# A decoder layer on eight cores: own rows rounded as columns and multiplied with a centred context, scales applied later

## The chip, the cores and the metric

The kernel runs on all eight cores of one Trainium2 chip, one copy of the program on each. The time is the device time in microseconds of the slowest core. In the traces PE is TensorE (PEld its weight load), DVE VectorE, ACT ScalarE, POOL GpSimd, SP the engine that issues the DMAs.

## What is computed

Input x is (4, 256, 256), a context of the same shape, and weights. With `_layernorm` without gain and bias:

```
x = x + attn(layernorm(x))            # 16 heads of 128, 4 key heads, window 128, rotary
xn = layernorm(x)
x = x + fp8(xn) @ fp8(ctx) + bias     # fp8(t): t * 448/max|t|, rounded to e4m3, times max|t|/448
h = layernorm(x)
logits = h @ router.T                 # 32 experts, softmax, the 4 largest, their shares sum to 1
x = x + sum_e share_e * (silu(h @ gate_e.T) * (h @ up_e.T)) @ down_e.T     # 96 wide
```

The largest value of fp8(xn) is taken over the whole tensor, so every core computes the attention of all four batches. Each core then finishes its own 128 rows.

## The kernel before, in words

Each engine has one instruction stream written out by hand; semaphores order them. Almost every float32 product is done as three products of rounded halves (`mm3`, L485: high·high, high·low, low·high). The high half is written by ACT, the low half by DVE or POOL.

**Attention.** There are 16 steps (4 batches by 4 key heads). A loop of turns on each engine interleaves the parts of neighbouring steps. Projections go through two PSUM banks, `proj_ps`, as a row of units: X is the transposition of a normed 128-row tile (L499), K a key, Q two query heads, V a value, A the spread of the context's maximum. Unit u may start on PE only when DVE has freed unit u-2, counted by `proj_free`. For a K or Q unit, ACT copies the swapped halves (`swap`, L819, L820) and then DVE multiplies by the cosine (L1066, L1069), which frees the bank. In turn 10 the unit X of batch 3, tile 1 (PE, L499) comes two units after Q of step 11, tile 1 (DVE, L1069). `maxima` (L1103, L1105) takes scores from PSUM, `pt_half` and `o_half` (L1043) write low halves of the transposed probabilities and of the head outputs, `rotate` (L1086) adds the sine part. POOL multiplies by the sine (L1488, L1492), writes `q_lo` (L1509) and divides the probabilities by their sums (L1519).

**Own rows.** In turn 9 DVE normalises the core's own rows for the second norm (`own_second_norm`, L1218) and adds the bias to them (L1229). POOL finishes the rounded context `ctx_q` in turn 8.

**After attention.** The maximum over all rows is spread by a transposition (L710). DVE scales and rounds the own rows (L1392 to L1401), PE transposes them (L718), DVE copies them from PSUM (L1404), PE multiplies with the context (L723), DVE forms the residual `x2` (L1409), its statistics and the centred rows `xc3` (L1411 to L1413), PE transposes those (L729), ACT and DVE write their halves (L1022, L1418), PE computes the logits (L778, L781) and then, in eight chunks of four experts, gate, up, the transposition of the hidden values (L752) and down (L763, L768). `keep_warm` (L704) puts products that nobody reads between them. The reciprocal standard deviation of the third norm is applied to the logits (L1424), inside Silu (L1012) and in the shares (L1433). POOL begins its remaining low halves of the experts' weights when the shares are ready.

## Time and profile before

| | us |
|---|---|
| runs | 307.78, 285.33, 286.21 (median 286.21) |
| profiled execution, its own time | 284.87 |
| its span on the slowest core | 283.1 |
| spans of the eight cores | 280.9 to 283.1 |
| busy: PE, DVE, ACT, POOL | 262.6, 241.0, 216.5, 191.9 |

In the profile a row of a timeline gives start, duration, engine, line, operation, output and inputs, and in brackets how long the engine had been idle and who ended that. The row of engine activity in 40 slices shows PE at nine tenths or more from slice 9 on, with two slices of nine tenths missing around 145 and 225 us.

### The profile page before, as it was taken

Reading aid. Unit: us, or ns where it says so; the run is one execution under the profiler, and the core shown is the slowest. Engines: PE = TensorE matmul, PEld = TensorE weight load, DVE = VectorE, ACT = ScalarE, POOL = GpSimd, SP = SyncE. Lnnn points to the kernel's source line nnn. Section 1 sums busy time; section 2 is a strip of 40 time slices with the busy share of each in tenths; the row PEclk is TensorE's granted clock in tenths of the full one; section 3 lists DMA queues with packets and bytes.
Section 4 is the critical chain, followed back from the end, with each engine's and each line's share of the span. In section 5 each row is a group of like instructions: output and inputs, shape, how many; then the busy total and the mean of one; then the engine's idle time right before and its main releaser. Section 6 shows DMA issues by size and latency. Waiting matters only on the chain.

```text
span 283.1 us, 5715 instructions; the slowest of 8 cores (280.9 to 283.1 us)
## 1 busy us (share of the span) xinstructions
PE 262.6 (93%) x1851; PEld 238.8 (84%) x1851; DVE 241.0 (85%) x650; ACT 216.5 (76%) x558; POOL 191.9 (68%) x159
## 2 busy tenths in 40 slices
PE   5587788999998999999979999999999989999996
PEld 2366577888998999899979998999999978779995
DVE  0659979999989899799999997989898685866983
ACT  1377699999999989697869896977978879148631
POOL 0048669856799895668778674669576849509970
PEclk9999999999999999999999999999999999999999
DMA  6876312000020000000008100000059000490000
GB/s 139 275 235 197 96 54 74 2 0 3 1 78 0 0 2 3 0 1 2 0 1 294 41 3 0 2 1 2 0 178 318 9 2 0 137 334 31 1 2 20
DMA packets 4781, 17.99 MB, mean 64 GB/s; under 512 B 912, under 2 KB 1808, under 8 KB 3600
## 3 DMA queue, kind: packets, MB, share of 16 engines
q1 hardware_dynamic: 4752, 17.63, 19.8%
q8 instruction: 15, 0.25, 0.3%
q14 instruction: 14, 0.11, 0.1%
HBM read 17.50 MB, written 0.13 MB: 62 GB/s over the span
## 4 chain that ended last, share of the span: by engine, by line
PE 67%; DVE 14%; ACT 10%; issue 5%; DMA 2%; POOL 0%; DVEq 0%; ACTq 0%; POOLq 0%
PE proj_ps L485 16%; PE acc_ps L485 10%; PE o_ps L485 10%; PE score_ps L485 6%; PE pt_ps L551 5%; PE score_ps L538 3%; PE gate_ps L485 3%; PE up_ps L485 3%; PE gate_ps L704 3%; ACT probs L860 3%; DVE q_rot L1086 2%; DMA x_res<-x_in 2%; PE acc L763 2%; DVE q_rot L1069 2%; ACT swap L819 2%
## 5 line engine op out<-in xcount | busy, mean ns | idle before, releaser
L860 ACT ACTIVATE probs<-probs,row_max 128x128 f32<-128x128 f32 (+1 forms) x128 | 57.2, 450 | 7.7 <-DVE row_max L1105 6.9
L1519 POOL TENSOR_TENSOR probs<-probs,row_inv 128x512 f32<-128x512 f32 (+1 forms) x32 | 47.9, 1499 | 9.0 <-DVE row_inv L1128 9.0
L1492 POOL TENSOR_TENSOR swap<-swap,sin_sb 128x512 f32<-128x512 f32 x32 | 46.2, 1445 | 8.5 <-ACT swap L820 8.4
L485 PE MATMUL proj_ps<-xnt_hi,proj_hi 128*128 128x256 f32 x160 | 47.7, 298 | 3.1 <-DVE q_rot L1069 1.1
L485 PE MATMUL proj_ps<-xnt_hi,proj_lo 128*128 128x256 f32 x160 | 45.2, 283 | 0.0
L485 PE MATMUL proj_ps<-xnt_lo,proj_hi 128*128 128x256 f32 x160 | 45.2, 282 | 0.0
L1086 DVE TENSOR_TENSOR q_rot<-q_rot,swap 128x512 f32<-128x512 f32 x32 | 40.3, 1259 | 0.1
L485 PEld LDWEIGHTS proj_ps<-xnt_hi,proj_hi 128*128 128x128 f32 x160 | 30.6, 192 | 5.5 <-DVE q_rot L1069 1.9
L485 PE MATMUL acc_ps<-out_hi,o_hi 128*128 128x256 f32 x120 | 33.8, 282 | 0.0
L485 PE MATMUL acc_ps<-out_lo,o_hi 128*128 128x256 f32 x120 | 33.5, 280 | 0.0
L485 PE MATMUL acc_ps<-out_hi,o_lo 128*128 128x256 f32 x120 | 33.5, 279 | 0.0
L1488 POOL TENSOR_TENSOR swap<-swap,sin_sb 128x256 f32<-128x256 f32 x16 | 13.2, 825 | 29.9 <-ACT swap L820 29.9
L1043 DVE TENSOR_TENSOR pt_lo<-pt_ps,pt_hi 128x512 fp32r<-128x512 f32 x48 | 32.6, 679 | 0.0
L1509 POOL TENSOR_TENSOR q_lo<-q_rot,q_hi 128x256 fp32r<-128x256 f32 x32 | 26.4, 827 | 7.6 <-ACT q_hi L850 7.5
L485 PEld LDWEIGHTS proj_ps<-xnt_lo,proj_hi 128*128 128x128 f32 x160 | 30.5, 191 | 0.4 <-issue 0.3
L485 PEld LDWEIGHTS proj_ps<-xnt_hi,proj_lo 128*128 128x128 f32 x160 | 30.5, 191 | 0.0
L551 PE MATMUL pt_ps<-ident,probs 128*128 128x128 f32 x192 | 28.7, 273 | 1.7 <-DVE pt_lo L1043 1.3
L819 ACT ACTIVATE swap<-proj_ps 64x512 f32<-64x512 f32 (+1 forms) x48 | 25.2, 524 | 6.4 <-PE proj_ps L485 5.3
L538 PE MATMUL score_ps<-k_rot,q_rot 128*128 128x128 f32 x128 | 25.1, 277 | 4.4 <-DVE row_max L1105 1.8
L551 PEld LDWEIGHTS pt_ps<-ident,probs 128*128 128x128 f32 x192 | 23.1, 140 | 6.3 <-issue 1.5
L872 ACT ACTIVATE pt_hi<-pt_ps 128x512 fp32r<-128x512 f32 x48 | 27.9, 586 | 0.0
L1105 DVE CUSTOM_DVE_ANT_0 probs<-score_ps,mask_sb 128x256 f32<-128x256 f32 x64 | 26.6, 416 | 0.0
(252 smaller groups left out, 819.7 us busy)
## 6 DMA issues: line engine op xcount, KB each, us to landing
raw_middle<-expert_in SPq DMA_DIRECT2D x3, 1152.0 KB, 12.6
raw_end<-expert_in SPq DMA_DIRECT2D x3, 1152.0 KB, 12.2
raw_early<-expert_in SPq DMA_DIRECT2D x2, 1152.0 KB, 9.4
stage<-wq_in SPq DMA_DIRECT2D x4, 512.0 KB, 4.7
stage<-wo_in SPq DMA_DIRECT2D x4, 512.0 KB, 4.4
x_res<-x_in SPq DMA_DIRECT2D x4, 256.0 KB, 6.0
ctx_raw<-ctx_in SPq DMA_DIRECT2D x1, 1024.0 KB, 8.8
stage<-wk_in SPq DMA_DIRECT2D x1, 512.0 KB, 7.5
```

Of the source, the lines that this page charges most:

```text
L485: last = nc.tensor.matmul(dst, a, b_, start=start and n == 0, stop=stop and n == 2, skip_group_check=skip)
L538: nc.tensor.matmul(bank[:, 0:W], q_rot[:, 0, s % 2, h, :], k_rot[:, s % 2, 0:W], start=True, stop=True)
L551: last = nc.tensor.transpose(pt_ps[:, m % 2, h * W:(h + 1) * W], probs[:, s % 2, h, c * W:(c + 1) * W], ident[:])
L819: nc.scalar.activation(swap[0:P // 2, j, 0:n], bank[P // 2:P, 0:n], ACT.Copy)
L860: last = nc.scalar.activation(p, p, ACT.Exp, bias=row_max[:, s % 2, h, blk:blk + 1], scale=-1.0, accum_out=row_sum[:, s % 2, h, blk:blk + 1])
L872: nc.scalar.activation(pt_hi[:, c, :], pt_ps[:, m % 2, :], ACT.Copy).then_inc(pt_hi_done, 1)
L1043: return nc.vector.tensor_tensor(dst, src, hi.bitcast(F32), ALU.subtract)
L1086: nc.vector.tensor_tensor(dst, dst, add, ALU.add).then_inc(rope_done, 1)
L1105: nc.vector.tensor_tensor_reduce(probs[:, s % 2, h, W:3 * W], bank[:, W:3 * W], mask_sb[:], -SCALE, 3e38, ALU.add, ALU.min, row_max[:, s % ...
L1492: nc.gpsimd.tensor_tensor(v, v, sin_sb[:].unsqueeze(1).to_broadcast([P, 2, T]), ALU.mult).then_inc(rope_sin, 1)
L1509: nc.gpsimd.tensor_tensor(q_lo[:, s % 2, hs, :], q_rot[:, 1, s % 2, hs, :], q_hi[:, s % 2, hs, :].bitcast(F32), ALU.subtract).then_inc(q_l ...
L1519: nc.gpsimd.tensor_tensor(p, p, inv, ALU.mult).then_inc(prob_norm, 1)
```

## The change

Most of what lay between the rounding and the third norm's columns is taken apart:

- In turn 9 DVE, after the bias, also computes the statistics of the biased own rows and centres them (`xc_own`). A new unit O in `proj_ps` transposes the normed and the centred own rows (PE, end of turn 12), and DVE copies both out of PSUM in turn 13 (`own_columns`).
- In turn 10 ACT centres the rows of the rounded context (`centre_ctx`, four activations).
- After the maximum, rounding is done on columns; its result `xqt` is float32 and goes straight to PE. The bank of the third norm's columns starts with the centred own rows times 1/scale (an identity product, L741) and adds the product of the centred context with `xqt` (four float32 products, L750). The old product for the residual follows (L757), with a bfloat16 copy that ACT writes.
- The columns are too large by a factor. It is put back with the reciprocal standard deviation in `third_scale` (POOL), which Exp, Silu and the shares use. The logits are compared before scaling.
- Gate of chunk 0 is split around the low half: its high parts run before the logits' low part.
- Of the `keep_warm` products after the maximum, 11 stand instead of 24. One 32 KB load (a bfloat16 identity) is gone.

```diff
+OWN_AFTER = 14
 WARM_START, WARM_NORMED, WARM_KEY = 3, 2, 1
 BRIDGE_KEY, BRIDGE_QUERY, BRIDGE_TURN, BRIDGE_PROBS, BRIDGE_ROWS, BRIDGE_SCORES = 1, 4, 4, 2, 2, 0
-WARM_ROWS, WARM_ROUND, WARM_CROSS, WARM_THIRD, WARM_ROUTER = 12, 12, 2, 8, 2
+WARM_ROWS, WARM_SCALED, WARM_ROUND, WARM_ROUTER = 12, 6, 4, 1
...
+        if s == OWN_AFTER:
+            units.append(("O", 0, 0))
...
+        ctx_c = sb(top, "ctx_c", [P, CC, C], F32)
+        minus_ctx_mean = sb(top, "minus_ctx_mean", [P, CC], F32)
+        inv_dq = sb(top, "inv_dq", [P, 1], F32)
+        third_scale = sb(top, "third_scale", [P, 1], F32)
...
+        xnt_own, xc_own = picked[:, 0, :], picked[:, 1, :]
...
+        xct_own = xn_own[:].rearrange("p (a n) -> p a n", a=CC)
...
-        logits_ps = small_ps[:, 0:E]
+        logits_ps = acc[:, 0:E]
...
+                def own_spread():
+
+                    unit = ("O", 0, 0)
+                    u = unit_no[unit]
+                    wait(pe, proj_free, u - 1)
+                    pe.wait_ge(own_centred, 1)
+                    for n, src in enumerate((xn_own, xc_own)):
+                        for cc in range(CC):
+                            cols = slice(n * C + cc * P, n * C + (cc + 1) * P)
+                            last = nc.tensor.transpose(proj_ps[:, u % 2, cols], src[:, cc * P:(cc + 1) * P], ident[:])
+                    last.then_inc(proj_full, 1)
...
+                    if turn + 2 == OWN_AFTER:
+                        own_spread()
...
+                keep_warm(WARM_SCALED)
+
+
+                pe.wait_ge(own_scaled, 1)
+                for cc in range(CC):
+                    nc.tensor.matmul(x3_ps[:, cc, :], ident[:], xct_scaled[:, cc, :], start=cc == 0, stop=False,
+                                     skip_group_check=True)
                 keep_warm(WARM_ROUND)
-                pe.wait_ge(late_loaded, 80)
-                pe.wait_ge(ctx_rounded, 1)
-                pe.wait_ge(xq_ready, 1)
-                for cc in range(CC):
-                    last = nc.tensor.transpose(xqt_ps[:, cc, :], xq[:, cc * P:(cc + 1) * P], ident16[:])
-                last.then_inc(xqt_full, 1)
-                keep_warm(WARM_CROSS)
+                pe.wait_ge(ctx_centred, 1)
                 pe.wait_ge(xqt_done, 1)
                 for cc in range(CC):
-                    last = nc.tensor.matmul(cross_ps, xqt[:, cc, :], ctx_q[:, cc, :], start=cc == 0, stop=cc == CC - 1)
+                    for n in range(CC):
+                        last = nc.tensor.matmul(x3_ps[:, cc, :], ctx_c[:, n, cc * P:(cc + 1) * P], xqt[:, n, :],
+                                                start=False, stop=n == CC - 1, skip_group_check=True)
+                last.then_inc(x3_full, 1)
+
+
+                pe.wait_ge(xqt16_done, 1)
+                for cc in range(CC):
+                    last = nc.tensor.matmul(cross_ps, xqt16[:, cc, :], ctx_q[:, cc, :], start=cc == 0, stop=cc == CC - 1)
                 last.then_inc(cross_full, 1)
-
-                keep_warm(WARM_THIRD)
-                pe.wait_ge(third_ready, 1)
-                for cc in range(CC):
-                    last = nc.tensor.transpose(x3_ps[:, cc, :], xc3[:, cc * P:(cc + 1) * P], ident[:])
-                last.then_inc(x3_full, 1)
...
-                keep_warm(WARM_ROUTER)
-
                 pe.wait_ge(router_low, 1)
                 pe.wait_ge(x3_hi, 1)
                 for cc in range(CC):
                     for n, half in enumerate((router_hi, router_lo)):
                         nc.tensor.matmul(logits_ps, x3t_hi[:, cc, :], half[:, cc, :], start=cc == 0 and n == 0, stop=False)
+                pe.wait_ge(chunk_low[0][GATE], 1)
+                wh, wl = (half[:, part_cols[GATE]].rearrange("p (a n) -> p a n", a=CC)
+                          for half in (high_chunk(0), low_chunk(0)))
+                for cc in range(CC):
+                    for n, w in enumerate((wh, wl)):
+                        nc.tensor.matmul(gate_ps[:, 0, 0:CI], x3t_hi[:, cc, :], w[:, cc, :], start=cc == 0 and n == 0,
+                                         stop=False)
                 pe.wait_ge(x3_lo, 1)
                 for cc in range(CC):
                     last = nc.tensor.matmul(logits_ps, x3t_lo[:, cc, :], router_hi[:, cc, :], start=False,
                                             stop=cc == CC - 1)
                 last.then_inc(logits_full, 1)
+                for cc in range(CC):
+                    last = nc.tensor.matmul(gate_ps[:, 0, 0:CI], x3t_lo[:, cc, :], wh[:, cc, :], start=False,
+                                            stop=cc == CC - 1)
+                last.then_inc(gate_full, 1)
                 for c in range(CHUNKS + 2):
                     if c < CHUNKS:
-                        hidden(c, GATE, gate_ps, silu_done, gate_full)
+                        if c:
+                            hidden(c, GATE, gate_ps, silu_done, gate_full)
...
+                def centre_ctx():
+
+                    act.wait_ge(ctx_rounded, 1)
+                    for cc in range(CC):
+                        nc.scalar.activation(ctx_c[:, cc, :], ctx_q[:, cc, :], ACT.Identity, scale=-1.0 / C,
+                                             accum_out=minus_ctx_mean[:, cc:cc + 1]).then_inc(ctx_mean, 1)
+                    act.wait_ge(ctx_mean, CC)
+                    for cc in range(CC):
+                        last = nc.scalar.activation(ctx_c[:, cc, :], ctx_q[:, cc, :], ACT.Identity,
+                                                    bias=minus_ctx_mean[:, cc:cc + 1])
+                    last.then_inc(ctx_centred, 1)
...
+                    if turn == 10:
+                        centre_ctx()
...
-                        act.wait_ge(third_rstd, 1)
+                        act.wait_ge(third_scaled, 1)
                     act.wait_ge(gate_full, c + 1)
                     wait(act, h_ready, c - 1)
                     nc.scalar.activation(sil[:, c % 2, :], gate_ps[:, c % 2, 0:CI], ACT.Silu,
-                                         scale=rstd_own[:, 1:2]).then_inc(silu_done, 1)
+                                         scale=third_scale[:, 0:1]).then_inc(silu_done, 1)
...
+                act.wait_ge(own_turned, 1)
+                act.wait_ge(inv_dq_ready, 1)
+                nc.scalar.activation(xct_scaled[:], xct_own, ACT.Identity, scale=inv_dq[:, 0:1]).then_inc(own_scaled, 1)
+                act.wait_ge(xqt_done, 1)
+                nc.scalar.activation(xqt16[:], xqt[:], ACT.Copy).then_inc(xqt16_done, 1)
                 act.wait_ge(x3_full, 1)
                 nc.scalar.activation(x3t_hi[:], x3_ps, ACT.Copy).then_inc(x3_hi, 1)
                 high_of_chunk(5, GATE, UP)
                 act.wait_ge(router_top, 1)
-                nc.scalar.activation(share[:], top8[:, 0:TOP_K], ACT.Exp, bias=minus_top[:, 0:1],
+                act.wait_ge(third_scaled, 1)
+                nc.scalar.activation(share[:], below_top[:], ACT.Exp, scale=third_scale[:, 0:1],
...
-                    nc.vector.tensor_tensor(x_own[:], x_own[:], bias_sb[:], ALU.add)
+                    link(dve, dve_chain, dve_links, nc.vector.tensor_tensor(x_own[:], x_own[:], bias_sb[:], ALU.add))
+                    link(dve, dve_chain, dve_links, nc.vector.bn_stats(stats_own[:, 0, :], x_own[:]))
+                    link(dve, dve_chain, dve_links, nc.vector.bn_aggr(mean_var_own[:, 0, :], stats_own[:, 0, :]))
+                    nc.vector.tensor_scalar(xc_own, x_own[:], mean_var_own[:, 0, 0:1], None,
+                                            ALU.subtract).then_inc(own_centred, 1)
+
+                def own_columns():
+
+                    u = unit_no[("O", 0, 0)]
+                    dve.wait_ge(proj_full, u + 1)
+                    nc.vector.tensor_copy(xnt_own, proj_ps[:, u % 2, 0:C])
+                    nc.vector.tensor_copy(xct_own, proj_ps[:, u % 2, C:2 * C].rearrange("p (a n) -> p a n", a=CC)
+                                          ).then_inc(proj_free, 1)
+                    dve.wait_ge(proj_free, u + 1)
+                    nc.vector.tensor_copy(amax_all[:, 0:1], amax_all[:, 1:2]).then_inc(own_turned, 1)
...
+                    if turn == OWN_AFTER - 1:
+                        own_columns()
...
-                chain(nc.vector.tensor_scalar(xs[:], xn_own[:], q_scale[:, 0:1], FP8_MAX, ALU.mult, ALU.min))
+                chain(nc.vector.tensor_scalar(xs[:], xnt_own, q_scale[:, 0:1], FP8_MAX, ALU.mult, ALU.min))
                 chain(nc.vector.tensor_scalar(magic[:].bitcast(U32), xs[:].bitcast(U32), EXP_BITS, None,
                                               ALU.bitwise_and))
                 chain(nc.vector.tensor_scalar(magic[:], magic[:], FP8_MIN_NORMAL, ROUND_TO_4_BITS, ALU.max, ALU.mult))
                 chain(nc.vector.scalar_tensor_tensor(out=xs[:], in0=xs[:], scalar=-FP8_MAX, in1=magic[:],
                                                      op0=ALU.max, op1=ALU.add))
-                nc.vector.tensor_tensor(xq[:], xs[:], magic[:], ALU.subtract).then_inc(xq_ready, 1)
-
-                dve.wait_ge(xqt_full, 1)
-                nc.vector.tensor_copy(xqt[:], xqt_ps).then_inc(xqt_done, 1)
+                nc.vector.tensor_tensor(xqt[:].rearrange("p a n -> p (a n)"), xs[:], magic[:],
+                                        ALU.subtract).then_inc(xqt_done, 1)
                 dve.wait_ge(dq_ready, 1)
                 dve.wait_ge(cross_full, 1)
                 chain(nc.vector.scalar_tensor_tensor(out=x2[:], in0=cross_ps, scalar=dq_scale[:, 0:1], in1=x_own[:],
                                                      op0=ALU.mult, op1=ALU.add))
+                dve.wait_ge(x3_hi, 1)
+                nc.vector.tensor_tensor(x3t_lo[:], x3_ps, x3t_hi[:].bitcast(F32), ALU.subtract).then_inc(x3_lo, 1)
                 chain(nc.vector.bn_stats(stats_own[:, 1, :], x2[:]))
                 chain(nc.vector.bn_aggr(mean_var_own[:, 1, :], stats_own[:, 1, :]))
-                nc.vector.tensor_scalar(xc3[:], x2[:], mean_var_own[:, 1, 0:1], None,
-                                        ALU.subtract).then_inc(third_ready, 1)
                 nc.vector.tensor_scalar(mean_var_own[:, 1, 1:2], mean_var_own[:, 1, 1:2], LN_EPS, None,
                                         ALU.add).then_inc(third_var, 1)
-                dve.wait_ge(x3_hi, 1)
-                nc.vector.tensor_tensor(x3t_lo[:], x3_ps, x3t_hi[:].bitcast(F32), ALU.subtract).then_inc(x3_lo, 1)
                 dve.wait_ge(logits_full, 1)
-                dve.wait_ge(third_rstd, 1)
-                chain(nc.vector.tensor_scalar(logits_sb[:], logits_ps, rstd_own[:, 1:2], None, ALU.mult))
+                chain(nc.vector.tensor_copy(logits_sb[:], logits_ps))
                 chain(nc.vector.max(top8[:], logits_sb[:]))
-                nc.vector.tensor_scalar(minus_top[:], top8[:, 0:1], -1.0, None, ALU.mult).then_inc(router_top, 1)
+                nc.vector.tensor_scalar(below_top[:], top8[:, 0:TOP_K], top8[:, 0:1], None,
+                                        ALU.subtract).then_inc(router_top, 1)
...
+                nc.gpsimd.tensor_scalar(inv_dq[:], inv_amax[:, 0:1], q_scale[:, 1:2], FP8_MAX, ALU.mult,
+                                        ALU.mult).then_inc(inv_dq_ready, 1)
...
+                pool.wait_ge(third_rstd, 1)
+                nc.gpsimd.tensor_tensor(third_scale[:], rstd_own[:, 1:2], dq_scale[:], ALU.mult).then_inc(third_scaled, 1)
```

DVE at the end of turn 9, before (`xn_own` and `x_own` are the own rows normed and with the bias, L1069 is Q of step 11, tile 1):

```order
L1218 TENSOR_SCALAR xn_own<-x_own,mean_var_own,rstd_own 128x256 [waits own_rstd]
L1229 TENSOR_TENSOR x_own<-x_own,bias_sb 128x256 [waits dve_chain]
L1043 TENSOR_TENSOR pt_lo<-pt_ps,pt_hi 128x512 [waits pt_hi_done]
L1103 ISA probs,row_max<-score_ps,mask_sb 128x128 [waits pt_full,score_full]
L1103 ISA row_max 128x1
L1105 ISA probs,row_max<-score_ps,mask_sb 128x256
L1105 ISA row_max 128x1
L1069 TENSOR_TENSOR q_rot<-proj_ps,cos_sb 128x2x2x128 [waits score_full,proj_act]
```

The same place in the changed kernel (`picked` holds `xc_own`):

```order
L1277 TENSOR_SCALAR xn_own<-x_own,mean_var_own,rstd_own 128x256 [waits own_rstd]
L1288 TENSOR_TENSOR x_own<-x_own,bias_sb 128x256 [waits dve_chain]
L1289 BN_STATS stats_own<-x_own 128x6 [waits dve_chain]
L1290 BN_AGGR mean_var_own<-stats_own 128x2 [waits dve_chain]
L1291 TENSOR_SCALAR picked<-x_own,mean_var_own 128x256 [waits dve_chain]
L1102 TENSOR_TENSOR pt_lo<-pt_ps,pt_hi 128x512 [waits pt_hi_done]
```

Three instructions stand ahead of everything that DVE does for turn 10.

PE after the maximum, before (`small_ps` holds the transposed rounded rows and the product, `ht_ps` the third norm's columns):

```order
L710 MATMUL small_ps<-ident,row_amax 128x128 [waits rows_ready]
L704 MATMUL gate_ps<-high_early 128x512 x12
L718 MATMUL small_ps<-ident,xq 128x128 [waits xq_ready,ctx_rounded,late_loaded]
L718 MATMUL small_ps<-ident,xq 128x128
L704 MATMUL gate_ps<-high_early 128x512 x2
L723 MATMUL small_ps<-ctx_q,xqt 128x256 [waits xqt_done]
L723 MATMUL small_ps<-ctx_q,xqt 128x256
L704 MATMUL gate_ps<-high_early 128x512 x8
L729 MATMUL ht_ps<-ident,xc 128x128 [waits third_ready]
L729 MATMUL ht_ps<-ident,xc 128x128
L704 MATMUL gate_ps<-high_early 128x512 x2
L778 MATMUL small_ps<-router_hi,x3t_hi 128x32 [waits x3_hi,router_low]
```

And in the changed kernel:

```order
L735 MATMUL small_ps<-ident,row_amax 128x128 [waits rows_ready]
L729 MATMUL gate_ps<-high_early 128x512 x6
L741 MATMUL ht_ps<-xct_scaled,ident 128x128 [waits own_scaled]
L741 MATMUL ht_ps<-xct_scaled,ident 128x128
L729 MATMUL gate_ps<-high_early 128x512 x4
L750 MATMUL ht_ps<-xqt,ctx_c 128x128 [waits xqt_done,ctx_centred]
L750 MATMUL ht_ps<-xqt,ctx_c 128x128 x3
L757 MATMUL small_ps<-ctx_q,xqt 128x256 [waits xqt16_done]
L757 MATMUL small_ps<-ctx_q,xqt 128x256
L729 MATMUL gate_ps<-high_early 128x512
L805 MATMUL acc<-router_hi,x3t_hi 128x32 [waits x3_hi,router_low]
```

Of the five waits for DVE or ACT between the maximum and the logits three remain on the way, and a new one (`own_scaled`) stands ahead of the product.

## Rows read from the trace of the kernel before

**Rows 1.** The page: busy time of the engines on the slowest core.
```profile
PE 262.6 (93%) x1851; PEld 238.8 (84%) x1851; DVE 241.0 (85%) x650; ACT 216.5 (76%) x558; POOL 191.9 (68%) x159
```
**Rows 2.** Windows, 147 to 226 us: PE, PEld, DVE, ACT, POOL busy, clock, DMA.
```profile
147.00:226.00 79.00, 78.99 (x601) 74.58 (x601) 72.18 (x205) 68.20 (x198) 56.30 (x47) 1.00 0.23 76
```
**Rows 3.** Timeline of PE, its first idle time after 147 us.
```profile
228.04 0.63 PE L551 MATMUL pt_ps<-ident,probs 128*128 128x128 f32 x4 [1.30 <-DVE pt_lo L1043]
```
**Rows 4.** Timeline of turns 9 and 10: DVE, POOL and PE, by start.
```profile
154.94 1.04 POOL L1519 TENSOR_TENSOR probs<-probs,row_inv 128x512 f32<-128x512 f32 x1 [0.47 <-DVE row_inv L1128]
...
155.34 0.79 DVE L1218 TENSOR_SCALAR xn_own<-x_own,mean_var_own,rstd_own 128x256 f32<-128x256 f32 x1
...
156.51 0.68 DVE L1043 TENSOR_TENSOR pt_lo<-pt_ps,pt_hi 128x512 fp32r<-128x512 f32 x1
...
157.20 1.90 POOL L1519 TENSOR_TENSOR probs<-probs,row_inv 128x1024 f32<-128x1024 f32 x1
...
157.66 0.69 DVE L1069 TENSOR_TENSOR q_rot<-proj_ps,cos_sb 128x512 f32<-128x512 f32 x1
...
158.48 0.38 PE L499 MATMUL proj_ps<-ident,xn 128*128 128x128 f32 x2
```
**Rows 5.** Timeline of turn 10: ACT, DVE and PE, by start.
```profile
162.15 0.38 ACT L820 ACTIVATE swap<-proj_ps 64x256 f32<-64x256 f32 x1
...
162.94 0.42 DVE L1066 TENSOR_TENSOR k_rot<-proj_ps,cos_sb 128x256 f32<-128x256 f32 x1
162.96 0.50 ACT L860 ACTIVATE probs<-probs,row_max 128x256 f32<-128x256 f32 x1
...
164.63 0.36 PE L485 MATMUL proj_ps<-xnt_hi,proj_hi 128*128 128x256 f32 x1
```
**Rows 6.** Timeline of PE: transpositions, a float32 product, rounded products.
```profile
185.77 0.60 PE L551 MATMUL pt_ps<-ident,probs 128*128 128x128 f32 x4
...
186.21 0.39 PE L538 MATMUL score_ps<-k_rot,q_rot 128*128 128x128 f32 x2
...
186.67 0.28 PE L485 MATMUL score_ps<-k_hi,q_lo 128*128 128x256 f32 x1
186.79 0.39 PE L538 MATMUL score_ps<-k_rot,q_rot 128*128 128x128 f32 x2
```
**Rows 7.** Timeline after the maximum, by start.
```profile
244.69 3.01 PE L704 MATMUL gate_ps<-high_early 128*128 128x512 f32 x12
...
247.19 0.42 DVE L1401 TENSOR_TENSOR xq<-xs,magic 128x256 bf16<-128x256 f32 x1
...
248.93 0.48 DVE L1409 SCALAR_TENSOR_TENSOR x<-small_ps,dq_scale,x_own 128x256 f32<-128x256 f32 x1 [0.58 <-PE small_ps L723]
...
250.54 0.44 PE L729 MATMUL ht_ps<-ident,xc 128*128 128x128 f32 x2
250.63 0.58 POOL L1545 TENSOR_TENSOR rstd_own<-mean_var_own,minus_half 128x1 f32<-128x1 f32 x1 [4.54 <-DVE mean_var_own L1415]
...
251.01 0.38 ACT L1022 ACTIVATE x3t_hi<-ht_ps 128x256 fp32r<-128x256 f32 x1 [9.64 <-PE ht_ps L729]
...
251.43 0.42 DVE L1418 TENSOR_TENSOR x3t_lo<-ht_ps,x3t_hi 128x256 fp32r<-128x256 f32 x1 [0.88 <-ACT x3t_hi L1022]
...
251.54 0.25 PE L778 MATMUL small_ps<-router_hi,x3t_hi 128*128 128x32 f32 x1
...
253.09 0.30 ACT L1026 ACTIVATE share<-top,minus_top 128x4 f32<-128x4 f32 x1 [0.23 <-DVE minus_top L1426]
...
255.59 2.07 DVE L1450 SCALAR_TENSOR_TENSOR hw<-up_ps,w_tok,sil 128x96 f32<-128x96 f32 x8 [0.68 <-ACT sil L1012]
...
256.64 0.55 PE L752 MATMUL ht_ps<-ident,hw 128*128 128x128 f32 x3
```
**Rows 8.** Core 4: PE's first long idle time, and 9 to 13 us (clock 0.57).
```profile
8.21 0.67 PE L499 MATMUL proj_ps<-ident,xn 128*128 128x128 f32 x4 [2.70 <-DVE xn L1181]
...
9.00:13.00 4.00, 4.00 (x13) 0.57 0.99 266
```

35 lines of the change are left out of this document (18 added, 17 removed).

## The prediction

> **What bounds the kernel now.** I read the page first. TensorE is busy for 262.6 of 283.1 us, VectorE for 241.0 [rows 1]. That is an average over stages, so I then asked for windows. From 147 to 226 us PE is busy for 78.99 of 79.00 us at full clock [rows 2]; its next idle time ends at 228.04 [rows 3]. In this stretch, the second half of attention, every microsecond that PE gets to do or has to wait for moves the end. VectorE has 72.18 us of work there and ScalarE 68.20, so neither is the bound, but both are close: what is put into them in one place can make PE wait. After attention the timeline shows something else. PE is called busy there, but by products that nobody reads (L704), and the chain of small steps from engine to engine sets the time: maximum, rounding, product, third norm, router, first hidden values. That chain ends where PE transposes the first hidden values, 256.64 [rows 7]. Behind it PE goes through the chunks without a pause to the end.
>
> So the change shortens the second place and pays in the first.
>
> **What it removes after the maximum.** Rounding on columns ends where it ended, 247.19 + 0.42 = 247.61 [rows 7]. PE starts 0.15 later (as it does after ACT: 251.01 + 0.38 = 251.39, PE at 251.54), so at 247.76. The products queued in front are ten `keep_warm` at 3.01/12 = 0.25, with a new wait for the scaled own columns between, and two float32 ones; from 244.69 that is about 3.1, so I take 247.87.
>
> The product itself is now four float32 matmuls. The nearest row is L538: from 186.21 to 186.79 lie one of them and three rounded ones of 186.79 - 186.67 = 0.12 each, which leaves 0.58 - 0.36 = 0.22 to 0.23 [rows 6]. Four take about 0.94. The Trainium skill (FP8 and Floating Point Precision, TensorE Precision Notes) says that true FP32 needs four passes through the array. By it, an estimate, four matmuls of 128 columns at 2.4 GHz take 0.85, and the sum would be 0.1 less; the row decides.
>
> PE ends at 248.81. ACT begins 0.25 later (now two transpositions of 0.11 from 250.54, ACT at 251.01), thus at 249.06 instead of 251.01: **1.95 us earlier**. It does not all reach the end, because the router depends on statistics that the old product still gives. This product stands behind the new one: its first matmul is at 248.81, and x2 some 0.5 later, the two matmuls and the latency that 250.54 to 251.01 shows for two others, thus at 249.33, 0.40 later than before. Then DVE does the low half first, another 0.42, and no longer centres x2 ahead of the variance, which saves 0.2 of the 1.70 that now lie between x2 and POOL's power. The power starts at 250.63 + 0.40 + 0.42 - 0.2 = 251.25 and takes 0.58 [rows 7]. `third_scale` on POOL follows; no row of it exists, so I take a fifth to a quarter of a microsecond, between 0.1 and 0.6, the power itself. That is 252.1. The exponential, which waits for it, starts near 252.17 instead of 253.09 [rows 7]. Logits and maximum, from the halves that are 1.95 earlier, are ready before that. The table load, Silu and the multiplication at 255.59, which had waited for Silu, all move by the same amount [rows 7]. The transposition at 256.64 comes at 255.72. **Gain 0.9 us.** PE's products of chunks 0 and 1 are ready 1.95 + 0.1 earlier, so it waits there for 1.0 to 1.3 us; this wait is what becomes of the rest of the gain. What follows is bound by PE and moves as a whole; POOL's low halves begin 0.9 earlier too.
>
> **What it adds in attention.**
>
> 1. *DVE, end of turn 9.* Behind the bias, which ends near 156.6 (`xn_own` ends at 156.13 [rows 4], and a sum of this size takes 0.42, as at 247.19 [rows 7]), come statistics, their aggregation and `xc_own`. The same kind of steps, two statistics, centring and variance, fill the 1.70 from x2 at 248.93 to the power at 250.63 [rows 7], which gives about 0.46 and 0.22 for these two. So the first starts at 156.63, the second near 157.09, `xc_own` at 157.31. POOL starts L1519 at 157.20 and holds it for 1.90 [rows 4]. `xn_own` is the same kind of instruction: it took 0.79 beside a POOL instruction that ran until 155.98 and ended 0.15 after that [rows 4]. So one price is: ends at 159.10 + 0.15 = 159.25. The other, with no holding, is about 0.35. All of DVE behind it comes later by 2.66 (159.17 instead of 156.51) or by 1.07. L1069 frees the bank at 158.35 and PE takes it with unit X at 158.48, with 0.13 to spare [rows 4]. PE waits **2.6 or 1.0 us**. I take 2.6, because the nearest row is the same kind of instruction with POOL on the same operation, and POOL is 0.1 us ahead.
>
> 2. *ACT, turn 10.* Four activations of 128x256: two with their sums at 0.50 [rows 5], a wait of 0.15, two of about 0.40, together 1.95. ACT has no idle time here. Behind them is the copy of key 12, which ends at 162.53; DVE needs it and frees the bank at 163.36; PE takes that bank at 164.63 [rows 5]. The spare time is 1.27, plus small changes of order. With 1.95 the wait is 0.4 to 0.7. I take **0.45**; bounds 0 (if ACT catches up) and 1.95.
>
> 3. *PE, turn 12.* Four float32 transpositions, 186.21 - 185.77 = 0.44 for four [rows 6]. PE is bound, so **0.44**; they cannot cost less than 0 nor, with a wait, much over 1.
>
> 4. *DVE, turn 13.* Two copies from PSUM at 0.42 like L1066 [rows 5] and a tiny one that may be held until POOL ends: 1.0 to 1.6. No PE work waits for them at once (the bank of unit O is next used by Q of step 15, a turn's third further), and DVE is idle for 79.00 - 72.18 = 6.8 us of this stretch [rows 2]. Cost 0; if that cover is gone, at most 1.
>
> The missing 32 KB load, two more POOL instructions and the copy `xqt16` on ACT, which is idle there, cost nothing.
>
> **Sum.** 2.6 + 0.45 + 0.44 - 0.9 = +2.6 us. The profiled execution took 284.87 (span 283.1 and 1.8 around it): 287.5. The median shown, 286.21, lies 1.3 above it, but one of its three runs is disturbed. The other two and the profiled one lie around 285.5, and from there the forecast is **288.1 us**. About 2% is what a measurement of this kernel tells from no change, so this counts as within 2%.
>
> **Rivals.**
>
> *A. DVE gets ahead of POOL.* If `xc_own` starts first, it takes 0.35 and step 1 costs 1.0. The sum is +1.0: 286.5. The Trainium skill (SBUF — State Buffer, Who interferes with whom) states that the engine that issues first gets the port pair the two share for the whole instruction, and the other blocks. By it 0.1 us decides between this rival and the forecast. For A speaks how narrow 157.31 against 157.20 is; against it, that POOL's instruction stands ready in its queue.
>
> *B. The clock falls in the new wait.* On core 4 PE stood idle for 2.70 us, and just behind it the granted clock is 0.57 over 4 us, between 2.4 and 1.2 GHz [rows 8]. That loses 4 x 0.43 = 1.7 us. A wait of 2.6 us at 158.5 is nearly as long, and of eight cores the slowest counts. Then +4.3: 289.8. Against it: the wait of 1.30 at 228 left the clock at full speed [rows 3], and PE had been working without a pause.
>
> *C. Attention swallows it.* The waits of steps 1 and 2 are taken back because PE's wait at 228 shrinks or the order shifts. Only 0.44 - 0.9 = -0.5 is left: 285.0, faster than before. Against it: the work that PE waits for at 228 comes from PE's own products and moves with them.
>
> *D. Slower by more than 2%.* The clock falls at 158.5 and once more in the wait of 1.3 us before 255.7, where only eleven of 24 filling products are left: 2.6 + 3.4 = +6.0, 291.5. It decides only if both happen on the same core, and the second wait is half as long as the one on core 4 [rows 8].
>
> *E. The tail gives nothing*, since the exponential waits on for `third_scale`: +3.5, 289.0.
>
> **Chances.** Forecast 0.35, A 0.2, B 0.2, C 0.12, D 0.05, E 0.08. The range from 284.8 to 290.3 takes in all but D, the ends of A and C, and scatter of half a microsecond. Faster by over 2% would need 280.5, below every case: 0.01. Slower by over 2% is D: 0.05. Within 2%: 0.94.
>
> **What would show it.** Step 1: DVE's instruction L1291 at about 1.9 us, and unit X (L499) of turn 10 with an idle time of about 2.6 behind DVE's `q_rot`. Step 2: an idle time of 0.4 to 0.7 at Q of step 12, tile 1. Steps 3 and 4: four transpositions in 0.44, no other new waits of PE until 229. Tail: from the first filling product behind the maximum to the transposition of the first hidden values (now 256.64 - 244.69 = 11.95) 0.9 less, with over a microsecond of idle time before it and the exponential waiting for POOL. The prediction is wrong if PE shows no wait at unit X, or if the exponential starts more than 1.3 us earlier.

## The result, and where the time went

| | us | ratio to before |
|---|---|---|
| before, median of 4 | 285.77 (284.7 to 286.21, and one of 307.78) | |
| changed, median of 4 | 288.78 (287.73 to 289.13) | 1.0112, 95% interval [1.0065, 1.0159] |

The kernel is 1.1% slower, 3.0 to 3.2 us. The forecast was 288.1 and 2.6 us. The single run of 307.78 is one that the kernel before had in a disturbed state of the chip; the ratio leaves it out.

The profiled execution took 287.73; its slowest core is 4. The cores come to the middle of the kernel at different times, so the times below are read between marks inside it, not from the start.

The page of the changed kernel, first what stands against [rows 1], then the row of the granted clock in 40 slices of 7.1 us:

```profile
span 285.9 us, 5729 instructions; the slowest of 8 cores (284.6 to 285.9 us)
...
PE 263.4 (92%) x1850; PEld 240.5 (84%) x1850; DVE 244.1 (85%) x654; ACT 219.0 (77%) x566; POOL 191.4 (67%) x161
...
PEclk9999999999999999999999799999999999999999
```

The 7 in slice 23 (157 to 164 us) is what to see there. The same row of the kernel before has no such digit in attention.

For the rest I put marks into PE's timeline. **A** is the end of its wait of 0.93 us at the scores of turn 9 (146.63 before, 145.96 after), **X** the transposition of batch 3, tile 1, **M** the transposition that spreads the maximum, **H** the first transposition of hidden values. H to the end of PE's last instruction is 23.8 us in every kernel of this study, so A to M and M to H hold all that moved. The rows of A and M in the kernel before (H is in [rows 7]):

```profile
146.63 0.46 PE L538 MATMUL score_ps<-k_rot,q_rot 128*128 128x128 f32 x2 [0.93 <-DVE row_max L1105]
244.61 0.32 PE L710 MATMUL small_ps<-ident,row_amax 128*128 128x128 f32 x1
```

Each number is the difference of two starts of PE's rows on the profiled slowest core, or on the core named:

```
                                        A to X   A to M   M to H
before                                  11.85     97.98    12.03
changed, core 4 (clock fell behind X)   14.43    102.69    10.86
changed, core 7 (clock did not fall)    14.43    101.26    10.86
```

Core 7 has A at 146.35 and X at 160.78; its M is 247.61. Here is the timeline of the changed kernel around X on core 4, set against [rows 4] (start, duration, engine, line, operation, output and inputs, in brackets the idle time before it and who ended it):

```profile
156.53 1.90 POOL L1590 TENSOR_TENSOR probs<-probs,row_inv 128x1024 f32<-128x1024 f32 x1
156.63 1.95 DVE L1291 TENSOR_SCALAR picked<-x_own,mean_var_own 128x256 f32<-128x256 f32 x1
159.66 0.68 DVE L1128 TENSOR_TENSOR q_rot<-proj_ps,cos_sb 128x512 f32<-128x512 f32 x1
160.39 0.56 PE L510 MATMUL proj_ps<-ident,xn 128*128 128x128 f32 x2 [2.43 <-DVE q_rot L1128]
```

L1291 is `xc_own`. POOL's division (L1590) starts 0.10 ahead of it and ends at 158.43; VectorE's instruction ends at 158.58. The copy for Q of step 11 (L1128) follows 1.1 later, and PE has waited 2.43 us for it. Windows of 4 us behind that wait, on core 4 and then on core 7 (PE, PEld, DVE, ACT, POOL busy, granted clock, DMA):

```profile
159.00:163.00 4.00, 2.61 (x14) 2.61 (x14) 3.81 (x15) 3.00 (x11) 0.70 (x1) 0.70 0.00 0
163.00:167.00 4.00, 4.00 (x30) 3.91 (x30) 2.73 (x12) 3.91 (x15) 0.56 (x1) 0.88 0.02 4
...
159.00:163.00 4.00, 2.22 (x19) 2.22 (x20) 3.94 (x14) 2.73 (x9) 1.09 (x1) 1.00 0.00 0
```

Core 4 does 14 matmuls in the first window and core 7 does 19, though core 4 had X 0.4 us earlier. On core 4 the granted clock went to the lower of its two levels (1.2 GHz) for about 4 us; on core 7 it stayed at 2.4 GHz. The two cores differ by 102.69 - 101.26 = 1.43 us from A to M, and that is the price of the fall. It came on cores 0, 1, 3, 4, 5 and 6. Core 2 had already fallen, in the 8 us behind A (granted clock 0.79 from 147 to 155), though its wait at A was 0.92, like that of every core there (0.92 to 0.94). That fall cost nothing: PE's rows came late, so its wait at X was 1.40 only, and A to M is 101.31, as on core 7. So the clock falls on six of the seven cores that wait 2.4 us at X, and the slowest of eight pays.

The four transpositions of unit O on core 4, two of each source:

```profile
196.81 0.38 PE L655 MATMUL proj_ps<-ident,xn_own 128*128 128x128 f32 x2
197.03 0.38 PE L655 MATMUL proj_ps<-ident,picked 128*128 128x128 f32 x2
```

The tail of the changed kernel, set against [rows 7]:

```profile
248.65 0.28 PE L735 MATMUL small_ps<-ident,row_amax 128*128 128x128 f32 x1
251.95 1.05 PE L750 MATMUL ht_ps<-xqt,ctx_c 128*128 128x128 f32 x8
252.84 0.38 PE L757 MATMUL small_ps<-ctx_q,xqt 128*128 128x256 bf16 x2
253.04 0.38 ACT L1080 ACTIVATE x3t_hi<-ht_ps 128x256 fp32r<-128x256 f32 x1 [0.97 <-PE ht_ps L750]
253.35 0.48 DVE L1482 SCALAR_TENSOR_TENSOR x<-small_ps,dq_scale,x_own 128x256 f32<-128x256 f32 x1 [1.73 <-PE small_ps L757]
255.11 0.57 POOL L1616 TENSOR_TENSOR rstd_own<-mean_var_own,minus_half 128x1 f32<-128x1 f32 x1 [4.69 <-DVE mean_var_own L1488]
255.76 0.19 POOL L1713 TENSOR_TENSOR third_scale<-rstd_own,dq_scale 128x1 f32<-128x1 f32 x1
256.05 0.30 ACT L1085 ACTIVATE share<-below_top,third_scale 128x4 f32<-128x4 f32 x1 [1.04 <-POOL third_scale L1713]
259.51 0.55 PE L781 MATMUL ht_ps<-ident,hw 128*128 128x128 f32 x3 [0.86 <-DVE hw L1521]
```

Counted from M: the third norm's columns are written at 253.04 - 248.65 = 4.39 (6.40 before, 251.01 - 244.61), the power starts at 6.46 (6.02 before), the exponential at 7.40 (8.48 before), H at 10.86 (12.03 before). The exponential's release is POOL's `third_scale`, and PE has 0.86 us of idle time ahead of H. It had none before.

### The profile page after: what moved, and what is told of

It is laid out like the page before. It is cut to its first block, busy times and chain, and to the rows that moved or that the text cites. A ratio compares the mean times of both kernels' runs of the same rounds, so it can differ in the third digit from the quotient of the medians.

```text
span 285.9 us, 5729 instructions; the slowest of 8 cores (284.6 to 285.9 us)
## 1 busy us (share of the span) xinstructions
PE 263.4 (92%) x1850; PEld 240.5 (84%) x1850; DVE 244.1 (85%) x654; ACT 219.0 (77%) x566; POOL 191.4 (67%) x161
## 4 chain that ended last, share of the span: by engine, by line
PE 60%; DVE 18%; ACT 11%; issue 7%; DMA 2%; POOL 1%; DVEq 0%; ACTq 0%; POOLq 0%
PE proj_ps L496 15%; PE acc_ps L496 9%; PE o_ps L496 9%; PE score_ps L496 6%; PE pt_ps L562 5%; PE score_ps L549 3%; ACT probs L911 3%; DVE q_rot L1145 3%; PE gate_ps L496 2%; PE up_ps L496 2%; DVE q_rot L1128 2%; PE acc L792 2%; DMA x_res<-x_in 2%; DVE k_rot L1145 2%; ACT swap L858 2%
## 5 line engine op out<-in xcount | busy, mean ns | idle before, releaser
L1590 POOL TENSOR_TENSOR probs<-probs,row_inv 128x512 f32<-128x512 f32 (+1 forms) x32 | 47.9, 1499 | 9.0 <-DVE row_inv L1187 9.0
L1563 POOL TENSOR_TENSOR swap<-swap,sin_sb 128x512 f32<-128x512 f32 x32 | 45.7, 1430 | 8.9 <-ACT swap L859 8.8
L1580 POOL TENSOR_TENSOR q_lo<-q_rot,q_hi 128x256 fp32r<-128x256 f32 x32 | 26.3, 824 | 7.7 <-ACT q_hi L901 7.6
```

Source lines behind the costliest of these rows:

```text
L1563: nc.gpsimd.tensor_tensor(v, v, sin_sb[:].unsqueeze(1).to_broadcast([P, 2, T]), ALU.mult).then_inc(rope_sin, 1)
L1580: nc.gpsimd.tensor_tensor(q_lo[:, s % 2, hs, :], q_rot[:, 1, s % 2, hs, :], q_hi[:, s % 2, hs, :].bitcast(F32), ALU.subtract).then_inc(q_l ...
L1590: nc.gpsimd.tensor_tensor(p, p, inv, ALU.mult).then_inc(prob_norm, 1)
```

## Experiments

All were timed against the kernel before. "Cores fallen" counts the cores whose granted clock dropped in attention; A to M and M to H are those of the slowest core of the profiled execution.

```
kernel                        against before, 95%       wait at X  cores fallen  A to M  M to H
before                                                    0          0            97.98   12.03
changed                       1.0112 [1.0065, 1.0159]    2.43       6 of 8       102.69   10.86
e1 other form                 1.0118 [1.0097, 1.0138]    2.54       5 of 8       102.76   10.86
e2 centring alone             1.0139 [1.0119, 1.0160]    2.65       5 of 8       102.37   11.97
e3 context alone              0.9993 [0.9981, 1.0006]    0          0            98.15   12.03
e4 all late                   0.9964 [0.9951, 0.9978]    0          0            97.97   10.92
e5 no division                1.0096 [1.0078, 1.0113]    1.95       4 of 8       102.09   11.14
e6 four statistics            1.0074 [1.0051, 1.0097]    1.74       1 of 8        99.97   11.98
e8 late, short scale          0.9966 [0.9954, 0.9978]    0          0            98.02   11.38
e9 the same, chunk 5 behind   0.9976 [0.9962, 0.9990]    0          0            98.01   10.74
e10 centring in turn 11       0.9999 [0.9985, 1.0012]    0          0            98.82   10.89
```

The count of the changed kernel leaves out core 2, which fell ahead of X.

My theory after the result: the loss in attention is VectorE's `xc_own`, held by POOL, then PE's wait, then the clock. The rivals: ScalarE's centring of the context has a part in it, VectorE's instruction is slow by itself, or the clock falls there whatever the wait.

### e2: the centring alone

```diff
-nc.vector.tensor_tensor(x_own[:], x_own[:], bias_sb[:], ALU.add)
+link(..., nc.vector.tensor_tensor(x_own[:], x_own[:], bias_sb[:], ALU.add))
+link(..., nc.vector.bn_stats(stats_own[:, 0, :], x_own[:]))
+link(..., nc.vector.bn_aggr(mean_var_own[:, 0, :], stats_own[:, 0, :]))
+link(..., nc.vector.tensor_scalar(picked[:, 1, :], x_own[:], mean_var_own[:, 0, 0:1], None, ALU.subtract))
```

> The kernel before with nothing but VectorE's three new instructions at the end of turn 9 (statistics of the biased own rows, their aggregation, centred rows into an unused buffer). Theory 1 (this alone makes the wait and the fall of the clock): PE waits 2.4 to 2.6 at unit X of turn 10, the granted clock is under 0.65 for about 4 us behind it, and the kernel is 4.0 to 4.4 us slower than before. Rival (the activations that centre the context have a part in it, or the wait without a fall of the clock is all that DVE causes): +2.4 to +2.6.

Measured: 289.75 against 285.78, +4.0 us. VectorE's last new instruction, and PE's first behind its wait:

```profile
157.78 1.94 DVE L1232 TENSOR_SCALAR picked<-x_own,mean_var_own 128x256 f32<-128x256 f32 x1
161.66 0.54 PE L499 MATMUL proj_ps<-ident,xn 128*128 128x128 f32 x2 [2.65 <-DVE q_rot L1069]
```

The three instructions alone make more than the whole loss of the changed kernel, which has the tail's gain to set against them. The rival with ScalarE in it falls.

### e3: the centring of the context alone

```diff
+if turn == 10:
+    centre_ctx()
```

> The kernel before with nothing but ScalarE's four activations that centre the rounded context, in turn 10. In the changed kernel PE showed no wait at Q of step 12 behind them, but it had lost 4 us just before, so ACT was not tight there. My step 2: PE waits 0.4 to 0.7 for them in turn 10 or 11, kernel +0.45 us. Rival (ACT has more room than I counted and takes the 1.95 back before anyone waits): +0.0. Without spare time anywhere: +1.95.

Measured: 285.53 against 285.78, no difference. In the trace PE comes 0.14 later: the first matmul of Q of step 12, tile 1, stands at 164.55 with A at 146.41, so 18.14 behind A, and before at 164.63 - 146.63 = 18.00 [rows 5].

```profile
161.09 0.42 ACT L844 ACTIVATE ctx_c<-ctx_q 128x256 f32<-128x256 bf16 x1
163.27 0.38 ACT L823 ACTIVATE swap<-proj_ps 64x256 f32<-64x256 f32 x1
164.07 0.42 DVE L1084 TENSOR_TENSOR k_rot<-proj_ps,cos_sb 128x256 f32<-128x256 f32 x1 [1.27 <-ACT swap L824]
164.55 0.39 PE L489 MATMUL proj_ps<-xnt_hi,proj_hi 128*128 128x256 f32 x1
```

ScalarE begins `centre_ctx` (L844) at 161.09 and copies for key 12 (L823, the first of its two copies) at 163.27, 16.86 behind A. Before, the second of the two stood at 162.15 [rows 5], 15.52 behind A, and the first 0.39 ahead of it, so the copies come 1.7 later. VectorE's multiplication by the cosine (L1084) waits for them, but starts 17.66 behind A where it started 16.31 behind [rows 5], only 1.35 later: before, the copies had been ready at 162.53 and VectorE came to them at 162.94, so 0.41 of the delay falls into time that was spare already. Less the 1.27 that PE has to spare, 0.08 is left, and PE's shift is 0.14, less than a third of the 0.45 that I took.

### e1: the same number by another form of instruction

```diff
-nc.vector.tensor_scalar(xc_own, x_own[:], mean_var_own[:, 0, 0:1], None, ALU.subtract)
+nc.vector.tensor_tensor(xc_own, x_own[:], mean_var_own[:, 0, 0:1].to_broadcast([P, C]), ALU.subtract)
```

> The changed kernel with one edit: xc_own is written by an operation of two tensors (the own rows minus the mean spread over the row) instead of an operation of a tensor and a scalar. The number computed is the same. Theory 1 (VectorE's L1291 took 1.95 us because POOL's division, 156.53 for 1.90, held something the two share, and only the tensor-and-scalar form needs it): the instruction takes about 0.43, as the bias did, DVE is 1.5 earlier, PE waits about 0.9 at unit X of turn 10 instead of 2.43, and with so short a wait the granted clock stays at full speed there, which gives back another 1.7. So 3.2 us faster than the changed kernel, near the kernel before: -0.5 to +0.5 us against it. Rival 2 (DVE would have been slow there in any form, because the instruction waits for its operands or for memory that POOL reads): the instruction stays near 1.9 and the time at +3. Rival 3 (the clock falls there whatever the wait): only 1.5 comes back, and the time is +1.5.

Measured: 289.43 against 285.78, +3.4 us by the ratio (3.65 by the medians), as in the changed kernel; the time did not move. VectorE's and POOL's rows:

```profile
157.76 0.43 DVE L1288 TENSOR_TENSOR x_own<-x_own,bias_sb 128x256 f32<-128x256 f32 x1
158.10 0.74 POOL L1580 TENSOR_TENSOR q_lo<-q_rot,q_hi 128x256 fp32r<-128x256 f32 x1 [0.53 <-ACT q_hi L901]
158.22 0.43 DVE L1289 BATCH_NORM_STATS2 stats_own<-x_own 128x6 f32<-128x256 f32 x1
158.80 1.89 POOL L1590 TENSOR_TENSOR probs<-probs,row_inv 128x1024 f32<-128x1024 f32 x1
158.90 2.08 DVE L1291 TENSOR_TENSOR picked<-x_own,mean_var_own 128x256 f32<-128x256 f32 x1
```

This expectation missed, and the mistake is in how I read the row of the bias. It took 0.43 in the form of two tensors, but from 157.76 to 158.19 POOL was idle nearly to the end (its L1580 starts at 158.10). So VectorE was ahead by 0.34 there, and never behind a POOL instruction. The statistics (L1289, one operand) did run beside L1580, and took 0.43. The Trainium skill (SBUF — State Buffer, Who interferes with whom) says just this: an instruction of VectorE with two inputs in SBUF contends with a POOL instruction that reads SBUF, since its second input comes through the interface that the two share, and one with a single SBUF input does not unless it runs in a mode that takes both ports. The trace agrees: 2.08 us for two tensors, 0.43 for the statistics. The 1.95 for tensor and scalar, with one tensor in SBUF, would be the mode that takes both ports; no row here shows in which mode an instruction runs.

### e5: POOL's instruction taken away

```diff
+if s == 9 and blk == 1:
+    cols = slice(W, W + 1)
+    p = probs[:, s % 2, :, cols]
 inv = row_inv[:, s % 2, :, blk:blk + 1].to_broadcast([P, REP, cols.stop - cols.start])
 nc.gpsimd.tensor_tensor(p, p, inv, ALU.mult).then_inc(prob_norm, 1)
```

> The changed kernel, in which POOL's division of the probabilities of step 9 that starts just ahead of xc_own (128x1024, 1.90 us) is cut to one column of each head, so the probabilities of that step are not all divided. VectorE's instructions are those of the changed kernel. Theory 1 (VectorE's operation on two operands in SBUF, in whichever form, stands still while POOL's operation of the same kind runs): L1291 takes 0.35 to 0.45 instead of 1.95, PE waits 0.9 to 1.0 at unit X of turn 10 instead of 2.43, the granted clock stays at full speed behind so short a wait, and the kernel is 0.2 to 0.3 us slower than before (1.0 wait and 0.44 transpositions less 1.17 in the tail). Rival (VectorE's instruction is slow by itself, from its operands or the semaphore chain ahead of it): it stays near 1.9 and the kernel at +3.

Measured: 288.12 against 285.47, +2.65 us, with a wait of 1.95. Not the 0.9 to 1.0 that I expected. VectorE and POOL:

```profile
157.38 0.21 POOL L1593 TENSOR_TENSOR probs<-probs,row_inv 128x4 f32<-128x4 f32 x1
157.48 1.49 DVE L1291 TENSOR_SCALAR picked<-x_own,mean_var_own 128x256 f32<-128x256 f32 x1
157.53 1.29 POOL L1563 TENSOR_TENSOR swap<-swap,sin_sb 128x512 f32<-128x512 f32 x1
160.78 0.44 PE L510 MATMUL proj_ps<-ident,xn 128*128 128x128 f32 x2 [1.95 <-DVE q_rot L1128]
```

The division is down to 0.21 us, and POOL goes straight on to the sine product (L1563), 157.53 to 158.82. `xc_own` ends at 158.97. That is what the run settles: the instruction is not slow by itself, for it went from 1.95 to 1.49 with nothing changed on VectorE (and e10 below has it at 0.35 with POOL idle), and its end follows the end of the POOL instruction beside it by the same 0.15 us each time (0.29 in the form of two tensors):

```
                                 POOL ends   VectorE ends   behind
before, xn_own [rows 4]            155.98       156.13        0.15
changed, xc_own                    158.43       158.58        0.15
e5, xc_own beside the sine         158.82       158.97        0.15
e1, xc_own as two tensors          160.69       160.98        0.29
e4, two tensors, turn 17           234.80       235.09        0.29
```

Which of the two counts as first? In e5 VectorE starts 0.05 ahead of the sine product, but 0.10 behind the shortened division, which runs to 157.59. Why the sine product then got in ahead of it is not shown. The order itself can be read from `rotate` and the low half of the key in the kernel before (core 2), both with two tensors in SBUF:

```profile
191.17 0.69 DVE L1086 TENSOR_TENSOR q_rot<-q_rot,swap 128x512 f32<-128x512 f32 x1
191.37 1.64 POOL L1492 TENSOR_TENSOR swap<-swap,sin_sb 128x512 f32<-128x512 f32 x1 [0.81 <-ACT swap L820]
...
212.63 0.75 POOL L1509 TENSOR_TENSOR q_lo<-q_rot,q_hi 128x256 fp32r<-128x256 f32 x1 [1.02 <-ACT q_hi L850]
212.68 0.97 DVE L1093 TENSOR_TENSOR k_lo<-k_rot,k_hi 128x256 fp32r<-128x256 f32 x1
```

At 191 VectorE is 0.20 ahead: it takes 0.69, and POOL's sine product 1.64 in place of the 1.29 of e5. At 212 POOL is 0.05 ahead: VectorE's low half takes 0.97 in place of 0.41 (162.60, with POOL's start at the same time) and ends 0.27 behind POOL's. Both come out so on all eight cores of all eleven kernels. In these pairs the one that starts second loses, and 0.05 us of lead is enough. POOL's lead over `xc_own` is 0.10, twice that.

### e6: a wait of another length, made without POOL

```diff
-nc.vector.tensor_tensor(x_own[:], x_own[:], bias_sb[:], ALU.add)
+link(..., nc.vector.tensor_tensor(x_own[:], x_own[:], bias_sb[:], ALU.add))
+for _ in range(4):
+    link(..., nc.vector.bn_stats(stats_own[:, 0, :], x_own[:]))
```

> The kernel before, with four more statistics of the biased own rows on VectorE at the end of turn 9, whose result nobody reads. In the changed kernel the statistics took 0.43 beside a running POOL instruction, so they should not be held: four of them, 0.46 apart, put 1.85 us into VectorE without POOL's part in it. Expected: each takes 0.43, though POOL's division of 1.90 runs; PE waits 1.7 at unit X of turn 10, between the 1.0 of short cover and the 2.4 to 2.65 behind which the clock fell on five or six of eight cores. If the wait alone costs, +1.7 us against before. If the clock already falls behind a wait of this length, about +3.4. I expect the first, with the clock falling on a minority of cores, so +1.7 to +2.5.

Measured: 287.52 against 285.47, +2.05 us.

```profile
157.41 1.81 DVE L1231 BATCH_NORM_STATS2 stats_own<-x_own 128x6 f32<-128x256 f32 x4
157.99 1.90 POOL L1521 TENSOR_TENSOR probs<-probs,row_inv 128x1024 f32<-128x1024 f32 x1
161.16 0.44 PE L499 MATMUL proj_ps<-ident,xn 128*128 128x128 f32 x2 [1.74 <-DVE q_rot L1069]
```

Four statistics in 1.81 us beside a division that began inside them: not held. PE waits 1.74, as expected (1.72 to 1.84 on the eight cores), and the clock falls on one core of eight, core 5, with 1.83. The slowest core had no fall, so it shows what a wait costs alone: X is 13.74 behind A, 1.89 later than before, and A to M is 1.99 longer. So another 0.10 goes where PE starts again, behind X.

With this the clock's part reads: wait of 1.74 at X, one core fell; 1.95, four; 2.43, 2.54 and 2.65, six, five and five; no wait there (before, e3, e4, e8 to e10), none. The rival "whatever the wait" falls. Within one kernel, cores that fell behind X are 1.2 to 1.6 us longer from A to M than cores that did not. Why one core falls and its neighbour with the same wait does not is not shown by any row here, and the length of one wait does not decide it: in e6 three cores with 1.83 or 1.84 kept full clock, and core 2 of the changed kernel fell behind 0.92.

### e4: the same work where engines are idle

```diff
 # VectorE: bn_stats, bn_aggr and centring (as two tensors) from turn 9 to turn 17, ahead of o_half
 # PE: own_spread behind the last output projection, into up_ps[:, 1]; keep_warm(WARM_ROWS - 2)
 # ScalarE, behind its last conversion:
+centre_ctx()
+act.wait_ge(own_columns_full, 1)
+nc.scalar.activation(xnt_own, up_ps[:, 1, 0:C], ACT.Copy).then_inc(xnt_turned, 1)
+nc.scalar.activation(xct_own, up_ps[:, 1, C:2 * C]..., ACT.Copy).then_inc(own_turned, 1)
```

> The changed kernel with its new work in attention moved to where the engines are idle: the three centring instructions of VectorE to turn 17 (it had an idle time of 1.9 there) and in the form of two tensors, the four transpositions on PE behind the last output projection in the place of two filling products, the two copies of columns and the centring of the context on ScalarE behind its last conversion (it was idle for 4.5 us there). Nothing is left out. If the loss is wholly in attention (2.4 wait, 1.8 clock, 0.44 transpositions) and the tail gains 1.17, the kernel is 1.1 to 1.3 us faster than before: about 284.6 on the median of 285.8. Rival (the tail gains only because PE arrives there in another state, or the copies delay the maximum or the rounding): between 0 and -0.8 against before.

Measured: 284.63 against 285.78, ratio 0.9964 [0.9951, 0.9978]: 1.15 us faster by the medians, 1.0 by the ratio. A to M is that of the kernel before, M to H 1.11 shorter.

```profile
234.26 0.83 DVE L1295 TENSOR_TENSOR picked<-x_own,mean_var_own 128x256 f32<-128x256 f32 x1
244.86 0.32 PE L732 MATMUL small_ps<-ident,row_amax 128*128 128x128 f32 x1
252.03 0.19 POOL L1708 TENSOR_TENSOR third_scale<-rstd_own,dq_scale 128x1 f32<-128x1 f32 x1
252.31 0.30 ACT L1085 ACTIVATE share<-below_top,third_scale 128x4 f32<-128x4 f32 x1 [0.68 <-POOL third_scale L1708]
255.78 0.55 PE L778 MATMUL ht_ps<-ident,hw 128*128 128x128 f32 x3 [0.86 <-DVE hw L1516]
```

`xc_own` is held here too (0.83), and nobody waits for it. So the tail's gain is real and independent of attention, and the loss came from the places where the new work stood.

### e10: steps 2 to 4 without step 1

```diff
 # VectorE: the three centring instructions from the end of turn 9 to turn 11, behind residual
+if turn == 11:
+    own_centre()
```

> The changed kernel with its three centring instructions on VectorE moved from the end of turn 9 to turn 11, behind the residual, where VectorE was idle for 0.7 us before; the centring of the context on ScalarE in turn 10, the unit of four transpositions in turn 12 and the copies in turn 13 stay as they are. It leaves the steps 2 to 4 of my prediction without step 1. Theory: no wait at unit X of turn 10, no fall of the clock, 0.44 for the transpositions, at most 0.3 for the rest, less 1.17 in the tail: 0.4 to 0.8 us faster than before. Rival (the copies or the unit O cost more once the 4 us of slack made by the first wait are gone): PE shows a new wait in turns 12 to 14 and the kernel is at or above the time before.

Measured: 285.47 against 285.6, no difference; 0.4 to 0.8 faster was expected. The trace says why it is less. No idle time of PE above 0.02 us stands between A and turn 17, so the wait and the fall are gone, as the theory has it. But set against the kernel before on core 2 of both, PE's rows come 0.16 later around 164 to 166 (the context, as in e3), another 0.27 around 173 to 177 (the centring, which the idle 0.7 of VectorE does not cover) and another 0.43 at unit O: 0.86 in all, against 1.15 of gain from M to H. That leaves 0.3 us, which the measurement cannot tell from nothing.

The run also has `xc_own` by itself. POOL is idle from 174.34 to 176.95:

```profile
175.07 0.35 DVE L1296 TENSOR_SCALAR picked<-x_own,mean_var_own 128x256 f32<-128x256 f32 x1
```

The same instruction that took 1.95 us behind the division and 1.49 behind the sine product takes 0.35 here.

### e8 and e9: a shorter way to the exponential

```diff
 # VectorE multiplies the variance by (1/scale)^2 while it adds the constant, so POOL's power is third_scale
-nc.vector.tensor_scalar(mean_var_own[:, 1, 1:2], mean_var_own[:, 1, 1:2], LN_EPS, None, ALU.add)
+nc.vector.tensor_scalar(mean_var_own[:, 1, 1:2], mean_var_own[:, 1, 1:2], inv_dq_sq[:, 0:1], inv_dq_sq[:, 1:2], ALU.mult, ALU.add)
 # PE: the logits' low part ahead of the gate of chunk 0
```

> The version with all new work in attention moved late (1.15 us faster than before), with two edits in the tail and nothing left out. VectorE multiplies the third variance by 1/scale squared while it adds the small constant, so that POOL's power gives third_scale itself and the separate multiplication (0.19 and a start) goes; and PE does the logits' low part ahead of the gate of chunk 0, so that the logits are ready 0.4 earlier. Theory (the exponential waits for third_scale and behind it everything to the first hidden values moves): exponential, Silu and the transposition of the first hidden values 0.2 to 0.27 earlier after the maximum, PE's idle time ahead of that transposition 0.86 less that, total 1.3 to 1.45 faster than before. Rival (the logits' chain, not third_scale, is the later of the two once it is shortened): less than 0.1 gained.

Measured: 284.48 against 285.47, the same as e4. M to H is 11.38, longer than e4's 10.92.

```profile
244.38 0.30 PE L734 MATMUL small_ps<-ident,row_amax 128*128 128x128 f32 x1
250.82 1.58 ACT L967 ACTIVATE high_late<-raw_end 128x768 fp32r<-128x768 f32 x2 [1.65 <-DMA raw_end<-expert_in]
250.99 0.57 POOL L1713 TENSOR_TENSOR third_scale<-mean_var_own,minus_half 128x1 f32<-128x1 f32 x1 [4.37 <-DVE mean_var_own L1486]
252.31 0.28 ACT L1087 ACTIVATE share<-below_top,third_scale 128x4 f32<-128x4 f32 x1
255.76 0.55 PE L780 MATMUL ht_ps<-ident,hw 128*128 128x128 f32 x3 [1.00 <-DVE hw L1519]
```

The scale is ready at 251.56, 7.18 behind M (in e4 at 252.22, 7.36), but the exponential starts at 252.31. ScalarE was at another thing: the conversion of chunk 5 (L967), which stands ahead of the exponential in its program, had waited 1.65 us for its transfer. SP issues this transfer 2.6 us ahead of M, here as in e4, and it takes between 5.0 and 9.0 us on the cores of these profiles; on this core, 3, it was the 9.0. On the seven other cores it took 5.5 to 8.3, and there PE's idle time ahead of H is down from 0.86 to 0.33 to 0.37: on them the theory held. As the slowest core counts, the expectation missed on core 3, by a cause that neither theory nor rival had: the shorter chain had used up the reserve of a transfer. (The same wait, 1.40 us on core 3 of e5, makes the 11.14 of its row in the table.) The next run takes it out of the way:

```diff
 nc.scalar.activation(x3t_hi[:], x3_ps, ACT.Copy).then_inc(x3_hi, 1)
-high_of_chunk(5, GATE, UP)
...
         silu(c)
+        if c == 0: high_of_chunk(5, GATE, UP)     # behind Silu of chunk 0
```

> The version with the short scale, with one more edit: ScalarE's first conversion of chunk 5 (two instructions, 1.58 us), which in the last run stood ahead of the exponential and waited until 250.82 for its transfer, so that the exponential began at 252.31 though its scale was there at 251.56, is put behind the Silu of chunk 0. Theory (that transfer, not the scale, had become the last of what the exponential waits for): the exponential starts 0.1 behind third_scale, the stretch from the maximum's transposition to that of the first hidden values is 10.6 us (11.38 with the conversion ahead, 10.92 with all work late and the old scale, 12.03 before), and the kernel is 1.4 to 1.5 us faster than before. Rival (the conversion now delays h_high or a later chunk on ScalarE or POOL, and PE waits there): what is gained comes back as idle time of PE between 258 and 270, and the kernel stays at -1.0.

Measured: 284.8 against 285.6, ratio 0.9976 [0.9962, 0.9990]. On core 2, the slowest one (on all eight the idle time ahead of H is 0.34 to 0.37):

```profile
252.21 0.57 POOL L1714 TENSOR_TENSOR third_scale<-mean_var_own,minus_half 128x1 f32<-128x1 f32 x1 [4.38 <-DVE mean_var_own L1487]
252.88 0.30 ACT L1086 ACTIVATE share<-below_top,third_scale 128x4 f32<-128x4 f32 x1 [2.48 <-POOL third_scale L1714]
255.06 1.57 ACT L967 ACTIVATE high_late<-raw_end 128x768 fp32r<-128x768 f32 x2
```

The exponential now follows the scale (252.78) by 0.10, PE's idle time ahead of H is down from 0.86 to 0.34 us, and M to H is 10.74, 1.3 shorter than before; 10.6 was expected. Nothing is given back behind H (23.8 us again). The timed gain, 0.8 us by the medians and 0.7 by the ratio, is less than the 1.3 of the trace and half of the 1.4 to 1.5 that I expected. A reason may lie ahead of A: the slowest core of this profile, 2, has A at 147.59, that of e4 at 146.89, and the other cores of e9 between 144.5 and 146.8. That is argued, not shown. The three late versions cannot be told apart by their times: their intervals overlap. All three are faster than both kernels of this case, by 0.2 to 0.4% against the kernel before.

## Why the prediction was right, and where it was not

**Step 1, VectorE at the end of turn 9.** By the plan: POOL 0.1 ahead, `xc_own` at 1.94, X 2.6 later. Measured: POOL 0.10 ahead, 1.95, X 14.43 - 11.85 = 2.58 later. From the statistics to `xc_own` lie 156.63 - 155.95 = 0.68, as counted (0.46 and 0.22). Rival A is out, because VectorE did not get ahead. I could have decided it from the trace that I had: the pairs at 191 and 212 us (shown with e5) say that the second one waits, and that 0.05 us of lead is enough. A wait costs 0.10 more than it shows (e6), which the sum did not have.

**Step 2, ScalarE's centring.** This term was mis-sized: 0.45 was taken, 0.14 to 0.17 came (e3, e10). The bounds had held it. I followed the copy to its bank and took everything beyond the 1.27 of spare time as lost. The 0.41 between the copy's end at 162.53 and VectorE's start at 162.94 [rows 5] were spare too, and I left them out; and the copies came 1.73 later, not 1.95 (e3). The sign that I named, an idle time at Q of step 12, did not come: PE's rows just stand later from there on.

**Step 3, four transpositions.** 0.44 in the sum; 196.81 to 197.03 to 197.25 on core 4, and 0.43 in e10.

**Step 4, the copies.** 0 in the sum, and 0 came. From A to M core 7 lost 101.26 - 97.98 = 3.28. Its rows, each counted from A and set against those of the kernel before, show where: they come 2.59 to 2.66 later from X on, 2.81 from the row that was at 164.84, 3.24 from the one at 193.35 (behind unit O), and 3.23 still at 228.04. So step 2 cost 0.16 in the changed kernel as well, and nothing was added behind unit O, where the copies stand (VectorE, 198.75 to 199.5). The last 0.05 come ahead of M.

**The clock.** This is the step that failed: the sum put the clock at nothing. The forecast had no fall and 0.35 of the chances, rival B had the fall and 0.2, and rival B is what happened: six cores of eight fell behind a wait of 2.43, at 1.4 us (1.7 in the rival). The row that I had, 2.70 us of idle time on core 4 with 0.57 behind it [rows 8], is one core of eight. In the same trace the first long wait is 2.55 to 4.67 us on the eight cores, and behind it the clock fell on cores 4 and 6 (2.70 and 2.55) alone; core 2 with 4.67 kept 1.00 from 9 to 13 us. So the row showed that a fall was possible, not that it was due. I gave more weight to the work that PE had done just before and to the wait of 1.30 that did no harm [rows 3], half as long. But of eight cores the slowest counts: where two of eight had fallen behind such waits, a fall on at least one should have been the likeliest case. Rival D, a second fall in the tail, did not come: the clock stayed up through the idle 0.86. Rival C did not come either: PE's wait that ends at 228.04 before [rows 3] is 1.32 us in the changed kernel.

**The tail.** Counted from M, the columns were forecast at 4.45 and came at 4.39, x2 at 4.72 and came at 4.70, the power at 6.64 and came at 6.46, the exponential at 7.56 and came at 7.40, and H at 11.11 and came at 10.86. The gain is 1.17 where 0.9 was taken. Of the missing 0.25, 0.16 lie between x2 and the power, and 0.09 between the exponential and H. The four float32 matmuls took 252.84 - 251.95 = 0.89 until the next product began, against 0.94 by the row. The estimate from the Trainium skill's four passes (FP8 and Floating Point Precision, TensorE Precision Notes) is 0.85; the trace lies in the middle of the two. That `third_scale` would be what the exponential waits for held; rival E is out. The idle time ahead of H was forecast at 1.0 to 1.3 us and is 0.86.

**The sum.** On a core that fell: +2.68 + 0.16 + 0.44 + 1.43 - 1.17 = +3.5. The two profiled spans differ by 285.9 - 283.1 = 2.8, since the slowest core of the changed kernel came to A 0.67 earlier than that of the kernel before; the timed difference is 3.0 to 3.2. That the forecast of 2.6 came this near is in part luck: the clock (1.43), which it left out, and the tail (0.25) and step 2 (0.3), which it took as worse than they were, lie on opposite sides, and the cores' arrival at A took off some more.

## What to carry to other kernels

Work that is taken off a chain of waits is not free where it is put: place it by the idle time of the engines, not by when its inputs are ready. Here the same new work cost 4.7 us in a saturated stretch and nothing some 75 us later. A VectorE instruction with two SBUF operands, or one of tensor and scalar like `xc_own`, that starts while a POOL instruction runs is to be costed by the end of that one; once it was the end of the next (e5). And when a chain has been shortened, look at what else stands in its engines' programs: the next last one may be a transfer whose reserve was the time saved.

## What the runs showed of the hardware

- An instruction of VectorE on SBUF operands that started while one of POOL ran ended behind POOL's (in e5 behind POOL's next one): by 0.15 us (tensor and scalar, 128x256), by 0.27 to 0.29 us (two tensors, 128x256; in two runs one of them spread over the row), by 0.56 us (two tensors, 128x512: L1086 before, 1.87 us from 208.60, behind a division that ended at 209.91), whatever its own 0.35, 0.41 to 0.43 or 0.69 us. POOL 0.05 us ahead was enough (212.63 and 212.68 before); with VectorE 0.20 us ahead VectorE took its 0.69 and POOL 1.64 instead of 1.29. Statistics with one operand (0.43, e6) and operations that read PSUM (0.69 for L1069 beside the division in [rows 4]) were not held.
- A single idle time of PE of 1.72 to 1.84 us, in an otherwise full stretch, was followed by a fall of the granted clock on one core of eight, 1.95 us on four, 2.4 to 2.65 us on five or six; the fall lasted some 4 us and cost 1.2 to 1.6 us. The length alone does not decide: a core fell behind 0.92 us in a stretch with other waits, and one kept its clock behind 4.67 us near the start. Since the slowest of eight cores counts, the kernel pays a fall though not every core has it.
- A fall ahead of a longer wait for another engine cost nothing: on core 2 of the changed kernel the clock fell behind A, the wait at X shrank from 2.4 to 1.40 us, and A to M is 101.31 against 101.26 without any fall.
- Behind its idle time PE lost another 0.10 us that no wait shows (A to M 1.99 longer where X was 1.89 later, e6).
